# Per-k waits for the normalised activations, a merged z4 loop and half-width squares in an 8-core Mamba/MoE layer

**Profile.** How to read it: one execution, slowest core, us unless ns; L and a number is a source line. 1 busy time by engine, 2 the same in 40 slices (tenths; PEclk the granted TensorE clock), 3 DMA queues, 4 the chain that set the end, 5 groups by cost and what they waited for, 6 DMA issues and landing times.

```text
span 2731.1 us, 26866 instructions; the slowest of 8 cores (2712.5 to 2731.1 us)
## 1 busy us (share of the span) xinstructions
PE 1907.7 (70%) x7719; PEld 777.8 (28%) x7719; DVE 395.8 (14%) x589; ACT 458.8 (17%) x762; POOL 355.3 (13%) x400
## 2 busy tenths in 40 slices
PE   4443443434416966999999999999788899888200
PEld 2111110000003422444444444444333333333000
DVE  0554342232362100000000000000000000000222
ACT  3332211232301111111111111111100000000100
POOL 1000000020200211222222222222100000000122
PEclk9665655555557989999999999999899999999555
DMA  7320002030151345444444444444343344443333
GB/s 106 51 31 0 0 0 62 12 112 1 71 144 23 72 100 117 77 77 78 78 77 78 78 78 77 78 78 76 79 83 83 85 90 91 93 93 70 108 138 131
DMA packets 67529, 203.22 MB, mean 74 GB/s; under 512 B 7420, under 2 KB 17789, under 8 KB 63302
## 3 DMA queue, kind: packets, MB, share of 16 engines
q0 software_dynamic: 38608, 124.49, 26.5%
q10 hardware_dynamic: 16128, 46.14, 4.6%
q1 hardware_dynamic: 12662, 30.87, 3.3%
HBM read 292.41 MB, written 33.55 MB: 119 GB/s over the span
## 4 chain that ended last, share of the span: by engine, by line
PE 66%; DVE 11%; DMA 9%; issue 7%; ACT 4%; POOL 3%; DVEq 0%; SPq 0%; ACTq 0%; POOLq 0%
PE pb L1124 16%; PE pb L1133 16%; PE pb L1178 5%; PE pb L1181 5%; PE pb L1193 4%; PE pb L1196 4%; DMA s_epf<-f_stash 3%; PE pb L1039 2%; PE pb L1048 2%; DVE s_xs L738 2%; PE pb L749 2%; DMA s_rdbuf<-Wrd 2%; POOL s_mr L862 1%; PE pb L1081 1%; DMA s_xhalf<-xT 1%
## 5 line engine op out<-in xcount | busy, mean ns | idle before, releaser
L1124 PE MATMUL pb<-s_z,s_gbuf 128*128 128x512 bf16 x2048 | 465.8, 381 | 12.6 <-DMA s_ubuf<-Wu 12.6
L1133 PE MATMUL pb<-s_z,s_ubuf 128*128 128x512 bf16 x2048 | 462.9, 379 | 0.0
L1124 PEld LDWEIGHTS pb<-s_z,s_gbuf 128*128 128x128 bf16 x2048 | 201.0, 98 | 256.6 <-issue 16.9
L1133 PEld LDWEIGHTS pb<-s_z,s_ubuf 128*128 128x128 bf16 x2048 | 200.3, 98 | 241.7
L1210 DVE TENSOR_TENSOR s_fstg<-pb,s_frbuf 128x512 f32<-128x512 f32 x32 | 20.6, 686 | 1545.3 <-PE pb L1196 1545.3
L1145 POOL TENSOR_TENSOR s_h<-s_gs,s_us 128x512 bf16<-128x512 bf16 x128 | 147.0, 1148 | 679.3 <-ACT s_us L1142 679.3
L1178 PE MATMUL pb<-s_h,s_dbuf 128*128 128x512 bf16 x512 | 211.2, 412 | 14.9 <-issue 14.6
L1181 PE MATMUL pb<-s_h,s_dbuf 128*128 128x512 bf16 x512 | 210.2, 410 | 0.0
L1193 PE MATMUL pb<-s_h,s_dbuf 128*128 128x512 bf16 x512 | 194.0, 379 | 4.2 <-PE pb L1181 4.2
L1196 PE MATMUL pb<-s_h,s_dbuf 128*128 128x512 bf16 x512 | 194.0, 379 | 0.0
L1139 ACT ACTIVATE s_gs<-pb 128x512 bf16<-128x512 f32 x128 | 76.5, 598 | 378.9 <-PE pb L1124 378.9
(11 more groups left out here) (194 smaller groups left out, 1452.6 us busy)
## 6 DMA issues: line engine op xcount, KB each, us to landing
s_gbuf<-Wg POOLq DMA_DIRECT2D x64, 512.0 KB, 5.2
s_ubuf<-Wu POOLq DMA_DIRECT2D x64, 512.0 KB, 7.1
s_dbuf<-Wd POOLq DMA_DIRECT2D x32, 1024.0 KB, 8.4
s_xcb<-xT POOLq DMA_DIRECT2D x5, 2048.0 KB, 18.4
s_xhalf<-xT SPq DMA_DIRECT2D x2, 4096.0 KB, 17.3
x_stash<-s_x2t ACTq DMA_DIRECT2D x32, 256.0 KB, 2.0
fr_stash<-s_frstg ACTq DMA_DIRECT2D x16, 512.0 KB, 5.4
s_frbuf<-fr_stash ACTq DMA_DIRECT2D x16, 512.0 KB, 7.5
```

What stands on the lines that cost most here:

```text
L1124: i2 = e.matmul(pb[bg][:, :], gbuf[ib][:, 128 * k:128 * (k + 1)], z4_sb[:, 1024 * k + hof:1024 * k + hof + 512], start=(k == 0), stop=(k = ...
L1133: i2 = e.matmul(pb[bu][:, :], ubuf[ib][:, 128 * k:128 * (k + 1)], z4_sb[:, 1024 * k + hof:1024 * k + hof + 512], start=(k == 0), stop=(k = ...
```

**Old kernel.**

| | us |
|---|---|
| time, median of three runs | 2726.57 |
| profiled execution, own time | 2732.91 |
| its span, slowest core | 2731.1 (cores 2712.5 to 2731.1) |
| PE busy | 1907.7 (70%) |
| ScalarE busy | 458.8 (17%) |
| VectorE busy | 395.8 (14%) |
| gate and up matmuls of the shared MLP | 465.8 + 462.9 |
| z4 stage, first to last VectorE operation | 752.3 to 803.7 |
| router matmuls | 804.1 to 814.1 |
| first routed matmul | 850.5 |

**Computes.**

```python
x = L0_attn_feat_patch                                   # (4, 2048, 2048) f32
x = x + _layernorm(_L0_attn_ref(_layernorm(x), ...))     # mixer: LN, in_proj to 96, conv3, SiLU,
                                                         # selective scan, out_proj to 2048, + residual
x = x + _layernorm(_L0_ffn_ref(_layernorm(x), ...))
# _L0_ffn_ref on tokens x:
logits = x @ router_weight.T                             # 8 columns
topk_vals, topk_idx = jax.lax.top_k(logits, 2)
topk_w = jax.nn.softmax(topk_vals, axis=-1)
comb_w = jnp.sum(topk_w * slot_mask, axis=-1)
shared = _mlp(x, sh_gate, sh_up, sh_down)                # 2048 -> 8192 -> 2048
routed = _mlp(x, r_gate, r_up, r_down) * comb_w[:, None] # 2048 -> 1024 -> 2048
return shared + routed
```

**Change tried.** Squares: pieces of 128x512 rather than 128x1024, still two buffers, one matmul each. z4 stage: all four broadcasts are made first, with one more buffer, and the loop runs over k outside and the two token halves inside; half 0 loads from ScalarE's queue, half 1 from SyncE's. The token of the last add of each k is kept in `r_z4t[k]`. Router, and the routed MLP's first two blocks: every matmul is an operation of its own with its own waits (router: `CW` and `r_z4t[k]`, nine semaphores; routed: the weights' load and `r_z4t[k]`), where one operation held 16 matmuls. The fence ahead of the router stays.

```diff
--- before.py
+++ after.py
@@ -281,7 +281,7 @@
     WB0 = RW_END
     gbuf = [at(f"s_gbuf{i}", (128, 2048), BF16, WB0 + 4096 * i) for i in range(2)]
     ubuf = [at(f"s_ubuf{i}", (128, 2048), BF16, WB0 + 8192 + 4096 * i) for i in range(2)]
-    xsq_bf = [at(f"s_xsqw{i}", (128, 1024), BF16, WB0 + 9216 + 2048 * i) for i in range(2)]
+    xsq_bf = [at(f"s_xsq{i}", (128, 512), BF16, WB0 + 1024 * i) for i in range(2)]
     nmu_bf = [at(f"s_nmub{i}", (1, 512), BF16, WB0 + 2048 + 1024 * i) for i in range(2)]
     du_bf = at("s_dub", (96, 512), BF16, WB0 + 4096)
     m96k = [at(f"s_m96k{i}", (96, 512), F32, WB0 + 5120 + 2048 * i) for i in range(2)]
@@ -373,6 +373,7 @@
     cast_bf2 = [atb2(f"s_castb2{i}", (128, 512), BF16) for i in range(2)]
     x2t = [atb2(f"s_x2t{i}", (128, 512), F32) for i in range(3)]
     bc_b2 = atb2("s_bcb2", (128, 512), F32)
+    bc_a2 = atb2("s_bca2", (128, 512), F32)
     comb_tm = atb2("s_combtm", (128, 8), F32)
 
     B3 = B2 + 64 * 1024
@@ -420,6 +421,7 @@
     r_bca = Res()
     r_bcb = Res()
     r_bcb2 = Res()
+    r_bca2 = Res()
     r_dA = [Res(), Res()]
     r_dBu = [Res(), Res()]
     r_xs = [Res(), Res()]
@@ -547,20 +549,16 @@
             return i
         t_sx = S.op("tensor", mm_sx, reads=[r_xcb[cc]], writes=[r_pb[0]],
                     waits=[t_xbf[c]] + CW)
-        for k2 in range(KC // 2):
-            kk = k2 % 2
-            tsq = S.op("scalar", lambda e, k2=k2, kk=kk, cc=cc: e.activation(
-                           xsq_bf[kk][:], xcb[cc][:, 1024 * k2:1024 * (k2 + 1)], AF.Square),
+        for k in range(KC):
+            kk = k % 2
+            tsq = S.op("scalar", lambda e, k=k, kk=kk, cc=cc: e.activation(
+                           xsq_bf[kk][:], xcb[cc][:, 512 * k:512 * (k + 1)], AF.Square),
                        reads=[r_xcb[cc]], writes=[r_xsq[kk]], waits=[t_xbf[c]])
-
-            def mm_sq(e, k2=k2, kk=kk):
-                e.matmul(pb[1][0:1, :], ones128bf[:], xsq_bf[kk][:, 0:512],
-                         start=(k2 == 0), stop=False)
-                return e.matmul(pb[1][0:1, :], ones128bf[:], xsq_bf[kk][:, 512:1024],
-                                start=False, stop=(k2 == KC // 2 - 1))
-            tmm = S.op("tensor", mm_sq,
-                       reads=[r_xsq[kk]], writes=[r_pb[1]] if k2 == 0 else [], waits=[tsq])
-            if k2 > 0:
+            tmm = S.op("tensor", lambda e, k=k, kk=kk: e.matmul(
+                           pb[1][0:1, :], ones128bf[:], xsq_bf[kk][:],
+                           start=(k == 0), stop=(k == KC - 1)),
+                       reads=[r_xsq[kk]], writes=[r_pb[1]] if k == 0 else [], waits=[tsq])
+            if k > 0:
                 r_pb[1].w = tmm
         t_sx2 = tmm
 
@@ -916,29 +914,36 @@
         ln4_toks.append((tF, tG))
 
     S.fence()
+    zb_a = [bc_a, bc_a2]
+    zb_b = [bc_b, bc_b2]
+    zr_a = [r_bca, r_bca2]
+    zr_b = [r_bcb, r_bcb2]
     for hc in range(2):
-        off = 512 * hc
-        s_r4, s_nm4 = 2 * hc, 2 * hc + 1
-        t_r4b = bcast(bc_a, r_bca, rows4[:, 512 * s_r4:512 * (s_r4 + 1)],
-                      r_rows4[s_r4], [ln4_toks[hc][0]], 3)
-        t_nm4b = bcast(bc_b, r_bcb, rows4[:, 512 * s_nm4:512 * (s_nm4 + 1)],
-                       r_rows4[s_nm4], [ln4_toks[hc][1]], 4)
-        for k in range(KC):
-            kk = k % 3
-            trl = S.dma("scalar" if k % 2 == 0 else "sync",
+        bcast(zb_a[hc], zr_a[hc], rows4[:, 512 * (2 * hc):512 * (2 * hc + 1)],
+              r_rows4[2 * hc], [ln4_toks[hc][0]], 3)
+        bcast(zb_b[hc], zr_b[hc], rows4[:, 512 * (2 * hc + 1):512 * (2 * hc + 2)],
+              r_rows4[2 * hc + 1], [ln4_toks[hc][1]], 4)
+    r_z4t = [None] * KC
+    for k in range(KC):
+        for hc in range(2):
+            off = 512 * hc
+            kk = (2 * k + hc) % 3
+            trl = S.dma("scalar" if hc == 0 else "sync",
                         lambda e, k=k, kk=kk, off=off: e.dma_start(
                             out=x2t[kk][:], in_=x2_st[k, :, off:off + 512]),
                         writes=[r_x2t[kk]], waits=[r_x2st[k]])
-            tz1 = S.op("vector", lambda e, kk=kk: e.tensor_mul(
-                           x2t[kk][:], x2t[kk][:], bc_a[:, :]),
-                       reads=[r_bca], writes=[r_x2t[kk]], waits=[trl, t_r4b])
-            tz2 = S.op("vector", lambda e, k=k, kk=kk, off=off: e.tensor_add(
+            tz1 = S.op("vector", lambda e, kk=kk, hc=hc: e.tensor_mul(
+                           x2t[kk][:], x2t[kk][:], zb_a[hc][:, :]),
+                       reads=[zr_a[hc]], writes=[r_x2t[kk]], waits=[trl])
+            tz2 = S.op("vector", lambda e, k=k, kk=kk, off=off, hc=hc: e.tensor_add(
                            z4_sb[:, 1024 * k + off:1024 * k + off + 512], x2t[kk][:],
-                           bc_b[:, :]),
-                       reads=[r_x2t[kk], r_bcb], writes=[r_z4] if (hc == 0 and k == 0) else [],
-                       waits=[tz1, t_nm4b])
+                           zb_b[hc][:, :]),
+                       reads=[r_x2t[kk], zr_b[hc]],
+                       writes=[r_z4] if (hc == 0 and k == 0) else [],
+                       waits=[tz1])
             if not (hc == 0 and k == 0):
                 r_z4.w = tz2
+        r_z4t[k] = tz2
     tap("x2st", x2_st[:, :, :].rearrange("a b c -> (a b) c"), list(r_x2st))
     tap("z4t", z4_sb[:, :], [r_z4.w], reads=[r_z4], q="gpsimd")
 
@@ -949,13 +954,15 @@
     for hc in range(2):
         off = 512 * hc
 
-        def mm_lg(e, off=off):
-            for k in range(KC):
-                i = e.matmul(pb[5][0:8, :], routerTbf[:, 8 * k:8 * (k + 1)],
-                             z4_sb[:, 1024 * k + off:1024 * k + off + 512],
-                             start=(k == 0), stop=(k == KC - 1))
-            return i
-        t_lg = S.op("tensor", mm_lg, reads=[r_z4], writes=[r_pb[5]], waits=CW)
+        for k in range(KC):
+            t_lg = S.op("tensor", lambda e, k=k, off=off: e.matmul(
+                            pb[5][0:8, :], routerTbf[:, 8 * k:8 * (k + 1)],
+                            z4_sb[:, 1024 * k + off:1024 * k + off + 512],
+                            start=(k == 0), stop=(k == KC - 1)),
+                        writes=[r_pb[5]] if k == 0 else [],
+                        waits=CW + [r_z4t[k]])
+            if k > 0:
+                r_pb[5].w = t_lg
         t_lge[hc] = S.op("scalar", lambda e, off=off: e.activation(
                              lgt_sb[:, off:off + 512], pb[5][0:8, :], AF.Copy),
                          reads=[r_pb[5]], writes=[r_lgt], waits=[t_lg])
@@ -1034,23 +1041,49 @@
             bu = (2 if ib == 0 else 6) + half
             hof = 512 * half
 
-            def mm_rg(e, ib=ib, hof=hof, bg=bg):
+            if ir < 2:
                 for k in range(KC):
-                    i = e.matmul(pb[bg][:, :], gbuf[ib][:, 128 * k:128 * (k + 1)],
-                                 z4_sb[:, 1024 * k + hof:1024 * k + hof + 512],
-                                 start=(k == 0), stop=(k == KC - 1))
-                return i
-            t_g = S.op("tensor", mm_rg, reads=[r_gbuf[ib], r_z4], writes=[r_pb[bg]],
-                       waits=[t_wrg[ir]])
-
-            def mm_ru(e, ib=ib, hof=hof, bu=bu):
+                    t_g = S.op("tensor", lambda e, ib=ib, hof=hof, bg=bg, k=k: e.matmul(
+                                   pb[bg][:, :], gbuf[ib][:, 128 * k:128 * (k + 1)],
+                                   z4_sb[:, 1024 * k + hof:1024 * k + hof + 512],
+                                   start=(k == 0), stop=(k == KC - 1)),
+                               reads=[r_gbuf[ib]] if k == 0 else [],
+                               writes=[r_pb[bg]] if k == 0 else [],
+                               waits=[t_wrg[ir], r_z4t[k]])
+                    if k > 0:
+                        r_pb[bg].w = t_g
+                if True:
+                    r_gbuf[ib].r.append(t_g)
                 for k in range(KC):
-                    i = e.matmul(pb[bu][:, :], ubuf[ib][:, 128 * k:128 * (k + 1)],
-                                 z4_sb[:, 1024 * k + hof:1024 * k + hof + 512],
-                                 start=(k == 0), stop=(k == KC - 1))
-                return i
-            t_u = S.op("tensor", mm_ru, reads=[r_ubuf[ib], r_z4], writes=[r_pb[bu]],
-                       waits=[t_wru[ir]])
+                    t_u = S.op("tensor", lambda e, ib=ib, hof=hof, bu=bu, k=k: e.matmul(
+                                   pb[bu][:, :], ubuf[ib][:, 128 * k:128 * (k + 1)],
+                                   z4_sb[:, 1024 * k + hof:1024 * k + hof + 512],
+                                   start=(k == 0), stop=(k == KC - 1)),
+                               reads=[r_ubuf[ib]] if k == 0 else [],
+                               writes=[r_pb[bu]] if k == 0 else [],
+                               waits=[t_wru[ir], r_z4t[k]])
+                    if k > 0:
+                        r_pb[bu].w = t_u
+                if True:
+                    r_ubuf[ib].r.append(t_u)
+            else:
...
```

(19 more changed lines are left out.)

**Forecast.** The prediction took the kernel ahead of the routed MLP as a serial chain across engines, so added time lies mostly on the path. Squares 13 + z4 0 + router 20 + routed blocks 7 = +40 us, 2767 us, range 2748 to 2783.

**Effect.** Change in run time: +1.6%.

The changed kernel takes 2770.85 us (median of nine runs) against 2727.27 us for the kernel before on the same chip: a ratio of 1.0158, 95% interval 1.0143 to 1.0173, or +43 us (39 to 47). The prediction said 2767 us, slower.

A forecast was written before the change was run, and what follows sets the result against it.

The forecast's parts named there:

- the router: Router matmuls ahead of the routed MLP: 32 at 0.7 to 1.0 us take 22 to 32 us, not 10; +20 us.
- the squares: ScalarE squares before the row statistics: two small buffers add about 2.6 us in each of five chunks, +13 us.
- the z4 stage: Stage ahead of the router: the 3.14 us stop goes, two more broadcasts of about 1.7 us each come first; net zero.
- the first two routed blocks: Routed blocks 0 and 1: 128 matmuls with two waits each, 0 to 0.11 us extra; +7 us.
- about 0.05 us a wait: Router on TensorE: the waits themselves cost issue time, roughly 0.05 us each.
- forecast pair of 1.23 us: Squares with two buffers: a pair needs 0.61 + 0.15 + 0.38 + 0.09 = 1.23 us; 14 squares take 8.6 us.
- 0.2 us a chunk: End of each chunk's squares: the shorter last matmuls save 0.2 us.
- the waits for each k: Router's per-k waits on z4: overlap nothing, as the fence holds the router until all of z4 is written.
- The strongest way to the other side: Router and routed waits cost nothing, squares stay 0.5 us each, z4 saves 3 us: about 2723 us; faster by over 0.2%: 0.03.

**Why the prediction was right, and where its terms were off.**

The kernel got 43 us slower (39 to 47) where +40 us was forecast: +20 for the router, +13 for the squares, nothing for the z4 stage, +7 for the first two routed blocks. The main cause is the router: 32 matmuls of which each waits for nine semaphores, eight of them long since reached. They run 1.0 us apart and take 32.3 us rather than 10.3. Grouped again, with all else changed, the kernel took 2751.36 us, 17 us above the kernel before; with the operations still separate but one wait each, 2752.68 us, 19 us above. Either gives back more than half of the 43 us. The second cause is the squares: alone they made the kernel 15 us slower (8 to 23).

Three of the four terms were of the right kind and about the right size. That the sum came within 3 us is in part luck: the stages measured +22, +17, 0 and +2, so the squares and the router were put 6 us too low together and the routed blocks 5 us too high.

The router was put at +20 us; it measured +22.0. The forecast took the spacing from a pair of matmuls in the kernel before, the second with nine waits, 1.01 us after the first and 0.45 us later than its data allowed. The spacing came out as read, 0.996 us in the mean of the first half. What it inferred from it was wrong by half: about 0.05 us a wait, as if the matmul's own 0.5 us came on top. Matmuls with two, five and nine waits are 0.24, 0.56 and 1.00 us apart: 0.11 us a wait, with the matmul running beside the waits and not after them. The forecast allowed 0.7 to 1.0 us for a matmul; the low end did not occur. The clock stayed at 0.50, the 1.2 GHz level, through all 32 matmuls, where with five waits it rose within the router; the spacing of 1.00 us is longer than a matmul at either level, so the waits set it.

The squares were put at +13 us; their five stretches grew by 17. The mechanism was right: with two buffers of half the size, ScalarE and TensorE take turns, and a pair costs a square, a signal, a matmul and a signal. The forecast pair of 1.23 us was met at the higher clock (14 squares in 8.64 us in the third chunk of the slowest core). The missing 4 us are the clock. In most chunks it falls to 0.50 partway, the matmul in the loop lengthens from 0.38 to 0.58 us, and the pair takes 1.45 us: the 14 squares take 46.4 us in the five chunks together (median of the cores) rather than 5 x 8.63 = 43.2. And the 0.2 us a chunk that one last matmul in place of two should have saved did not come, since that one runs at the lower clock: from the last square to the end of the statistics it is 3.6 to 3.7 us in both kernels. With four narrow buffers the loss is gone (70.0 to 71.5 us for the five stretches, before 69.8).

The z4 stage was put at zero, as a trade of the stop between its halves against two more broadcasts ahead of the first load. The first load's wait grew by 3.5 us and the stop of 3.1 us went; the stage takes 61.2 us for 60.9. That the waits for each k would overlap nothing, because the fence ahead of the router (a wait for all that was issued before it) holds it until the last z4 add, fits the trace: the last z4 add ends at 826.09 us and the first router matmul starts at 826.45, though the add that it names as its own was done some 48 us earlier. No run left the fence out.

The routed blocks are the term that was mis-sized: +7 us forecast, +2.1 measured. The forecast took 0 to 0.11 us extra for each of 128 matmuls. At the measured pace a group of 16 takes 4.05 us where the matmuls alone take 3.45, which would be 0.6 x 8 = 4.8 us if every group paid. The first ones don't. A matmul at the lower clock is 0.43 us behind the one before, more than its two waits need, and the blocks begin at that clock. An estimate from these rows: on the slowest core ten matmuls pass at 0.43 us, in which the waits gain 10 x (0.43 - 0.24) = 1.9 us, and at 0.6 us a group that lasts some three groups more; three passed at the old pace. The cores differ as this account asks: on the five where the first group took 5.4 us or less, since the clock rose sooner, the slower pace began inside block 0, and on the one where it took longest it began only in the second group of block 1. The account was not tried by a run of its own.

The strongest way to the other side, that reached semaphores pass for free and ScalarE keeps its pace, falls: one wait does pass unseen, nine do not.

Left open: some 2 to 3 us of the 43.6 us between the two spans lie outside the stages read here. How large the z4 stage's share is below 0.2% was not resolved by timing.

**What to carry to other kernels.**

A wait for a semaphore that was reached long ago is still an instruction: count the waits ahead of each operation in a stream of short matmuls, and wait for constants once. Where a matmul each 0.2 us is wanted, keep one wait ahead of it, or group the matmuls. A finer wait brings overlap only if nothing coarser stands ahead of it; look for the fence first. When a buffer shared by two engines is halved, double the number of buffers, or the exchange between the engines becomes the pace.

**What the runs showed of the hardware.**

Waits ahead of a matmul cost TensorE's instruction stream 0.11 us each, in a straight line from two (matmuls 0.24 us apart) over five (0.56) to nine (1.00). They run beside the matmul before: one wait with a 512-column matmul at the higher clock is not seen (16 in 3.61 us, grouped or not), and five cost the same at either clock. The Trainium skill, "Advanced Engine Details and Errata", "Network/Comms", gives 50 to 100 ns for reading a semaphore's value from the sequencer on this chip; if that is what a wait does, these runs lie just above its upper end.

A ScalarE square costs less than its length in the profile when squares follow one another: 0.947 us apart for 1024 columns, each 1.04 us long in the trace, and 0.519 us apart for 512 columns, each 0.61 us long. The difference, 0.428 us for 512 columns, leaves 0.09 us fixed. The Trainium skill, "Perfetto Trace Analysis", "Optimizing Scalar/DVE Operations", has about 93 ns for ScalarE on SBUF; the trace agrees.

The granted clock can fall in a loop in which TensorE does one short matmul at a time: in the first chunk of the slowest core it went from 1.00 to 0.50 at 49.4 us, after eight squares and their matmuls at one per 0.62 us, and the loop then ran at one per 0.73 us. It did so in four of the five chunks of that core and not in the third, where the clock stayed at 1.00 for all 14; on six of the eight cores it fell in all five. So a loop with buffers that are too small may cost more than its first microseconds show.
